# A fused cross-attention, delta-rule and feed-forward kernel: an earlier first rotary sum, key weights loaded in two halves, delta queries kept in PSUM, and value outputs scaled one instruction later

## The chip, the cores and the metric

The kernel runs on one core of one Trainium2 chip. The metric is the device time of one execution in microseconds (us); lower is better. The kernel before was run three times: 2641.53, 2645.44 and 2647.58 us, median 2645.44 us.

## The reference, cut to what matters

The input is x (16 x 64 tokens, 1024 wide) and a context (16 x 512 x 256). Three residual blocks follow each other, each behind a layer norm. All matrix products have about fp32 accuracy.

```python
# 1. latent cross-attention, 16 heads
q_hk  = (norm(x) @ Wq.T).reshape(B, S, H, 128)
q_big = rope(einsum('bshk,hkq->bshq', q_hk, w_kc_q))        # 768 wide per head
q_r   = einsum('bshq,hqr->bhsr', q_big, W_qr)               # 64 wide
kv_r  = rope(kv_c)                                          # the context, 256 wide
k_r   = einsum('bld,hdr->bhlr', kv_r, W_kr)
attn  = softmax(einsum('bhsr,bhlr->bhsl', q_r, k_r))
ctx   = einsum('bhsd,hkd->bhsk', attn @ kv_r, w_kc_kv)
x     = x + ctx @ Wo.T
# 2. DeltaNet over the 16-long axis, 16 heads of 128
q, k, v = (silu(conv4(norm(x) @ W)) for W in (Wq, Wk, Wv))
q, k  = l2norm(q) * d ** -0.5, l2norm(k)
o     = delta_rule(q, k, v, beta)       # S += k (beta (v - k S));  o = q S
o     = o * rsqrt(mean(o * o) + eps) * g_norm
x     = x + o @ Wo
# 3. three linear layers with relu
x     = x + W3 relu(W2 relu(W1 norm(x)))
```

## The kernel before

The 1024 tokens lie along the free axis and features along the 128 partitions. A weight or activation that must keep fp32 accuracy is held as two f16 tiles, a high part and the remainder (`whi`, `wlo`; `xnh`, `xnl`; `QR`, `QRL`), and a product is three f16 matmuls. ScalarE (ACT) makes the high part, VectorE (DVE) or GpSimd (POOL) the remainder. Five engine programs are written out by hand in stage order (`xa`, `xb`, `xo`, `dk`, `dq`, `dv`, `do`, `f1` to `f3`); they meet only at counting semaphores, and every engine executes its own list strictly in order. SBUF is one `arena` cut by hand into named regions that later stages reuse, so a load may have to wait for the last reader of what lay there.

**Query stage (`xa`).** It loops over 16 heads. TensorE (PE) projects the next head's query (`unit_mm`, L177), expands this head's query in three parts p of two chunks each (L553), and contracts the rotated chunks with the fp32 `wqr` (`qr_pe`, L511). Between L553 and L511 the rotation of part p is four products on DVE (`rotate`, L615: two per chunk, chunk k against a cosine table and against the other chunk's sine table) and two sums on POOL (`add`, L655). `add` waits for all four products of its part (`xc_rd`). POOL does, per head, `add(h,0)`, the remainder of the next expansion weights (L650), `add(h,1)`, the remainder of the next projection weights (`split_lo_scaled`, L163), `add(h,2)`. PE's `qr_pe(h,0)` stands between the second and the third expansion of the head; the next projection waits for the L163 remainder (`w_rdy`).

**From `xa` to `xb`.** During head 15 the four 512 KB pieces of the key weights are loaded into the region of the normed input, after its last use (`w_used` 16), and split by ACT (L721) and DVE (L725) in the middle of the head. The key tables `kcos`, `ksin` overlay those pieces, so they are loaded after the last split (`wk_lo` 4). After them come the context rotation (`kmul` on DVE L736 and L740, sum on POOL L1007, high part L958, remainder L745), the four absorbed query halves of batch 0 (`qa`, PE L796, ACT L952, DVE L995), the rotation of the context's second layout (`kmul(0,1)`), and then `batch(0)`: per tile r, scores (L810), maximum (L967), Exp (L930), weights (L938, L977), with the next batch's query halves and the value weights' split (L721, L725) in between.

**Residual stages (`xo`, `do`).** After the last chunk's square ACT runs a one-element Sqrt (`ln_root`, L328) which brings the table load, then the layer norm's steps.

**Delta queries (`dq`).** Per head: projection (L177); ACT splits the next weights (L158, L152) and takes the first tap (L1145); DVE adds three taps (L1159); ACT writes Silu into SBUF `sv` in (b t) order out of (t b) order (L1149, so the write steps 64 bytes), then the f16 copy `qdh` (L1355), the square `qsq` (L1356), and the high part of the previous head's masked products (L1345); DVE makes `qdl` (L1383) and the remainder of those products (L1375), and only then may PE overwrite bank 4 with this head's products (`prod_pe`, L1170, which waits for `p_lo`). PE runs gemm(h+1) between gemm(h) and prod(h).

**Delta values (`dv`).** Per step, DVE's list is: tap, remainder `WT[1]` (L1573), tap, remainder `OT[1]` (L1578), tap, weights' remainder (L167), the sum of output squares (L1591, L1593), `SVT[1]` (L1598), and last the scaling of the outputs in bank 4 (L1602), which waits for POOL's power (L1629). ACT copies the scaled outputs (`OT[0]`, L1554) before it splits the next weights (L136). PE's `out(h)` (L1170) waits for L1578 of the step.

Of the kernel before, what the change touches and what calls it, by code (L numbers as in the profile page):

```python
# [63 lines left out]
def build(nc, io):  # L64
    ctx = ExitStack()
    with ctx:
# [394 lines left out]
        xc_rd = sem("wide_query_rotated")  # L461
        y_sum = sem("rotary_sum")
# [11 lines left out]
        def xa_sp(e):  # L474
# [7 lines left out]
            load_wqr(e, 1, 1)  # L482
            e.wait_ge(w_rdy, 1)
# [43 lines left out]
        def xa_pe(e):  # L527
# [33 lines left out]
            for p in (1, 2):  # L561
                qr_pe(e, 15, 1, 7, p)

        def xa_act(e):
# [17 lines left out]
            def head(h, hs, i):  # L582
# [4 lines left out]
                if last:  # L587
                    for piece in range(4):
                        wk_hi_part(e, 0, piece)
                if not first:  # L590
                    qr(h - 1)
                if not last:
                    q(h + 1, 1 - hs)
            wide(0, 0, 0)
            q(0, 0)
            heads(e, head)
            qr(15)

        def xa_dve(e):
# [5 lines left out]
            def rotate(h, p):  # L605
# [4 lines left out]
                for k in range(2):  # L610
# [3 lines left out]
                    for dst, table in ((rt[p][2 * k], rcos[:, j, :]), (rt[p][2 * k + 1], rsin[:, other, :])):  # L614
                        ins = e.tensor_tensor(dst.rearrange("p (b s) -> p b s", s=S), x, bc(table, NB), ALU.mult)  # L615
                    ins.then_inc(xc_rd, 1)
# [6 lines left out]
            def head(h, hs, i):  # L623
                first, last = isinstance(h, int) and h == 0, isinstance(h, int) and h == 15
                rotate(h, 0)
                if last:
                    for piece in range(2):
                        wk_lo_part(e, 0, piece)
# [3 lines left out]
                if not last:  # L632
                    q(h + 1, 1 - hs)
                else:
                    for piece in (2, 3):
                        wk_lo_part(e, 0, piece)
# [4 lines left out]
            e.wait_ge(y_used, 47)  # L641
            kmul(e, 0, 0)
            qr(15)

        def xa_pool(e):
# [27 lines left out]
        wk = [[f16((64, 96)[a] + 8 * k, H * DC).rearrange("p (h d) -> p h d", d=DC) for k in range(2)] for a in range(2)]  # L673
        wkst = [[f32(80 + 4 * n, TOK) for n in range(4)], [f32(k, TOK) for k in (128, 132, 176, 180)]]
# [4 lines left out]
        kvst = [f32(156, TOK), f32(160, TOK)]  # L679
# [38 lines left out]
        def wk_hi_part(e, a, n):  # L718
            if n == 0:
                e.wait_ge(wk_ld[a], 64)  # L720
# [1141 lines left out]
```

## Time and profile before

The profiled execution took 2644.42 us, of which the span from the first to the last instruction is 2642.6 us.

| stage | stretch, us | length, us | PE busy, us | granted clock |
|---|---|---|---|---|
| first layer norm | 0 to 46.8 | 46.8 | 27.2 | 0.96 |
| query stage, heads 0 to 13 | 46.8 to 420 | 373.2 | 353.6 | 1.00 |
| heads 14, 15 and start of attention | 420 to 500 | 80.0 | 50.6 | 0.80 |
| attention | 500 to 926 | 426.0 | 418.8 | 0.99 |
| output projection and layer norm | 926 to 1121 | 195.0 | 184.4 | 0.96 |
| delta keys | 1121 to 1350 | 229.0 | 219.1 | 0.96 |
| delta queries | 1350 to 1566 | 216.0 | 194.7 | 0.97 |
| delta values | 1566 to 1771 | 205.0 | 199.0 | 0.99 |
| output projection, layer norm | 1771 to 1967 | 196.0 | 188.2 | 1.00 |
| feed-forward | 1967 to 2643 | 676.0 | 666.5 | 0.99 |

PE busy counts matmul time in the stretch; the granted clock is the mean share of full speed. What is missing between length and PE busy is what another engine, a transfer or a wait can cost.

### The profile page before, as it was taken

How to read it: one execution, taken by the hardware profiler on the slowest of the kernel's cores; microseconds unless marked ns; L12 is line 12 of the kernel's file. 1: busy time of each engine (PE TensorE's matmuls, PEld its weight loads, DVE VectorE, ACT ScalarE, POOL GpSimd, SP SyncE). 2: the span in 40 equal slices, each digit the busy share in tenths (PEclk: the TensorE clock that was granted, in tenths of full speed). 3: DMA queues.
4: the chain of work that ended last, by engine and by line, in shares of the span. 5: the costliest groups of instructions: out<-in, count | busy, mean ns of one | idle time of the engine just before them, and what ended most of it. 6: DMA issues, size and time to landing. Idle time of an engine off the chain costs nothing.

```text
span 2642.6 us, 39987 instructions
## 1 busy us (share of the span) xinstructions
PE 2502.1 (95%) x15441; PEld 1199.4 (45%) x15441; DVE 1304.5 (49%) x1575; ACT 969.2 (37%) x1235; POOL 852.0 (32%) x465
## 2 busy tenths in 40 slices
PE   6999997799999999989998999999989999999999
PEld 2333332455555544445544445554444444444444
DVE  5666667677777611267766657773142211111111
ACT  4222212566666511244455555552123322112111
POOL 4676767566677300110049015540020000000000
PEclk9999999799999999989999999999999999999999
DMA  3111112455555431111131216563111111111121
GB/s 132 34 51 48 36 51 91 117 119 116 114 116 116 83 127 50 40 36 46 45 60 40 56 36 118 115 119 78 52 35 48 55 49 48 56 48 49 55 72 63
DMA packets 275526, 186.17 MB, mean 70 GB/s; under 512 B 240513, under 2 KB 244609, under 8 KB 275329
## 3 DMA queue, kind: packets, MB, share of 16 engines
q1 hardware_dynamic: 257472, 181.84, 26.5%
q0 software_dynamic: 1088, 2.16, 0.5%
q10 hardware_dynamic: 16896, 1.18, 0.4%
q8 instruction: 51, 0.84, 0.1%
q14 instruction: 19, 0.15, 0.0%
HBM read 128.39 MB, written 6.42 MB: 51 GB/s over the span
## 4 chain that ended last, share of the span: by engine, by line
PE 67%; issue 12%; POOL 10%; DVE 6%; ACT 4%; DMA 1%; ACTq 0%; SPq 0%; POOLq 0%; DVEq 0%
PE ps L177 49%; PE ps L825 6%; PE ps L810 5%; POOL arena L655 5%; POOL arena L1623 2%; PE ps L1170 2%; PE ps L840 2%; PE ps L796 2%; DVE arena L1159 2%; POOL wlo L163 1%; POOL small L1629 1%; ACT arena L1149 1%; POOL arena L650 1%; DVE arena L615 1%; PE ps L300 1%
## 5 line engine op out<-in xcount | busy, mean ns | idle before, releaser
L177 PE MATMUL ps<-arena,whi 128*128 128x512 f16 x5120 | 1324.2, 381 | 32.1 <-DVE arena L375 17.2
L177 PEld LDWEIGHTS ps<-arena,whi 128*128 128x128 f16 x5120 | 493.9, 98 | 667.5 <-issue 70.7
L177 PE MATMUL ps<-arena,wlo 128*128 128x512 f16 x2560 | 765.5, 381 | 0.0
L167 DVE SCALAR_TENSOR_TENSOR wlo<-wst,whi 128x1024 f16<-128x1024 f32 x112 | 138.8, 1239 | 617.4 <-ACT whi L136 617.4
L177 PEld LDWEIGHTS ps<-arena,wlo 128*128 128x128 f16 x2560 | 251.3, 98 | 304.8 <-issue 4.9
L136 ACT ACTIVATE whi<-wst 128x1024 f16<-128x1024 f32 x112 | 118.2, 1056 | 717.9 <-PE ps L177 715.9
L655 POOL TENSOR_TENSOR arena<-arena 128x1024 f32<-128x1024 f32 x96 | 227.2, 2388 | 127.1 <-DVE arena L615 127.1
L615 DVE TENSOR_TENSOR arena<-ps,arena 128x1024 f32<-128x1024 f32 x192 | 221.4, 1216 | 89.2 <-PE ps L553 89.2
L810 PE MATMUL ps<-arena 128*128 128x512 f16 x768 | 186.2, 387 | 6.3 <-DVE consts_sb L977 4.1
L825 PE MATMUL ps<-arena 128*128 128x512 f16 x768 | 176.2, 379 | 0.5 <-DMA arena<-consts_sb 0.5
L1159 DVE SCALAR_TENSOR_TENSOR arena<-ps,vecs_sb,arena 128x960 f32<-128x960 f32 x144 | 165.1, 1146 | 12.1 <-DVE arena L1159 7.3
L350 POOL TENSOR_TENSOR arena<-arena 128x1024 f32<-128x1024 f32 x24 | 56.4, 2386 | 345.7 <-ACT arena L339 345.7
L1149 ACT ACTIVATE arena<-arena 128x1024 f32<-128x1024 f32 x48 | 94.0, 1959 | 179.0 <-DVE arena L1159 179.0
L1170 PE MATMUL ps<-arena 128*128 128x128 f16 (+1 forms) x1536 | 109.8, 225 | 35.6 <-DVE arena L1375 16.8
L553 PE MATMUL ps<-arena 128*128 128x512 f16 x576 | 132.5, 379 | 1.3 <-DVE arena L615 1.3
L930 ACT ACTIVATE ps<-ps,small 128x512 f32<-128x512 f32 x128 | 84.7, 662 | 115.5 <-DVE small L967 115.5
L1170 PEld LDWEIGHTS ps<-arena 128*128 128x128 f16 (+1 forms) x1536 | 98.4, 100 | 60.6 <-issue 37.3
L511 PE MATMUL ps<-arena 128*64 128x512 f32 x384 | 97.5, 630 | 29.9 <-POOL arena L655 29.9
L810 PEld LDWEIGHTS ps<-arena 128*128 128x128 f16 x768 | 71.5, 99 | 87.5 <-DVE consts_sb L977 5.0
L825 PEld LDWEIGHTS ps<-arena 128*128 128x128 f16 x768 | 72.8, 98 | 84.6 <-issue 1.6
L745 POOL TENSOR_TENSOR arena<-arena 128x1024 f16<-128x1024 f32 x30 | 63.8, 2127 | 122.0 <-ACT arena L958 122.0
L967 DVE TENSOR_REDUCE small<-ps 128x1 f32<-128x512 f32 x128 | 87.7, 685 | 3.9 <-PE ps L810 3.9
(130 smaller groups left out, 2358.8 us busy)
## 6 DMA issues: line engine op xcount, KB each, us to landing
wst<-wstream SPq DMA_DIRECT2D x160, 512.0 KB, 3.6
arena<-ctx SPq DMA_DIRECT2D x32, 512.0 KB, 3.9
arena<-abstream SPq DMA_DIRECT2D x16, 384.0 KB, 4.5
arena<-xT SPq DMA_DIRECT2D x8, 512.0 KB, 6.8
arena<-wk SPq DMA_DIRECT2D x8, 512.0 KB, 5.4
arena<-xT SPq DMA_DIRECT2D x1, 4096.0 KB, 12.6
out<-arena SPq DMA_DIRECT2D x8, 512.0 KB, 3.0
arena<-abstream SPq DMA_DIRECT2D x16, 192.0 KB, 2.4
```

What stands on the lines that cost most here:

```text
L136: e.activation(whi[:, s, :], wst[:, s, :], ACT.Copy, scale=W_SCALE).then_inc(w_hi, 1)
L167: e.scalar_tensor_tensor(out=wlo[:, s, :], in0=wst[:, s, :], scalar=W_SCALE, in1=whi[:, s, :], op0=ALU.mult, op1=ALU.subtract).then_inc(w_ ...
L177: mm = e.matmul(dst[:, c * HALF:(c + 1) * HALF], w, x[:, k0 + k, c * HALF:(c + 1) * HALF], start=(first and k == ks[0] and a == 0), stop=( ...
L511: mm = e.matmul(bank(6 + c)[R * k:R * k + R, :], wqr[hs][:, j * R:(j + 1) * R], rt[p][2 * k][:, c * HALF:(c + 1) * HALF], start=(p == 0), ...
L553: mm = e.matmul(bank(2 + 2 * k + c), w, x[:, c * HALF:(c + 1) * HALF], start=(a == 0), stop=(a == 2))
L615: ins = e.tensor_tensor(dst.rearrange("p (b s) -> p b s", s=S), x, bc(table, NB), ALU.mult)
L655: e.tensor_tensor(rt[p][2 * k], rt[p][2 * k], rt[p][3 - 2 * k], ALU.add).then_inc(y_sum, 1)
L810: mm = e.matmul(bank(2 + r % 4), QA[s][d][w][:, r * P:(r + 1) * P], KV[s][0][x][:, d * L:(d + 1) * L], start=(n == 0), stop=(n == 5))
L825: mm = e.matmul(bank(d), KV[s][1][w][:, c * DC + d * P:c * DC + (d + 1) * P], AT[g][x][:, c, :], start=(n == 0), stop=(n == 11))
L1149: e.activation(sv[0 if name == "dv" else par].rearrange("p (b t) -> p t b", t=T), yc.rearrange("p (t b) -> p t b", t=T), ACT.Silu).then_in ...
L1159: e.scalar_tensor_tensor(out=yc[:, DB * back:], in0=bank(2 * par, 2)[:, 0:n], scalar=convw[name][:, bass.ds(m * 4 + (3 - back), 1)], in1=y ...
L1170: mm = e.matmul(dst[:, cols], w[i][:, cols], x[j][:, cols], start=(a == 0), stop=(a == 2))
```

## The change

Five things are edited.

1. **Rotary sums.** The second chunk's two products change places, and the first of POOL's two sums waits for three products (`xc_h`) instead of four.
2. **Key weights.** The first half (two pieces of the old four, as four of 512 columns) gets staging of its own, is loaded at the start of the stage and before step 14, and is split in heads 1 and 14. Head 15 loads only the second half, its ACT split stands after the `QR` copy of head 14, and its DVE split behind the last products. The first set of key tables and the context are loaded ahead of these pieces; the second set of tables still overlays them and waits for their split (`wk_lo` 2). Two of batch 0's query halves are made inside `xa`, two behind the first scores tile; the next batch's first two halves move from tiles 0 and 1 to 2 and 3.
3. **Layer norm.** The one-element Sqrt moves ahead of the last chunk's square.
4. **Delta queries.** Silu writes into the projection's own PSUM banks instead of `sv`; Square comes before the f16 copy; the projection waits until `qdl` of two heads before is made.
5. **Delta values.** The scaling L1602 moves from the end of a step to behind the next step's first tap, and ACT's weight split moves ahead of the copy of the scaled outputs.

```diff
 # xa_sp
             load_wqr(e, 1, 1)
+            load_early(e, 0)
+            load_early(e, 1)
...
-            with e.Fori(1, 8) as i:
+            with e.Fori(1, 7) as i:
                 step(i * 2, 0)
                 step(i * 2 + 1, 1)
+            for n in (2, 3):
+                e.wait_ge(we_lo, n - 1)
+                load_early(e, n)
+            step(14, 0)
+            step(15, 1)
 # new helpers
+        def load_early(e, n):
+            e.dma_start(west[n % 2], io["wk"][0, :, n * HALF:(n + 1) * HALF]).then_inc(we_ld[n % 2], 16)
+        def early_hi(e, n):
+            e.wait_ge(we_ld[n % 2], 16 * (n // 2) + 16)
+            e.activation(wkv[0][:, n * HALF:(n + 1) * HALF], west[n % 2], ACT.Copy, scale=W_SCALE).then_inc(we_hi, 1)
+        def early_lo(e, n):
+            e.wait_ge(we_hi, n + 1)
+            e.scalar_tensor_tensor(out=wkv[1][:, cols], in0=west[n % 2], ..., in1=wkv[0][:, cols]).then_inc(we_lo, 1)
 # xa_pe, after the heads
-            for p in (1, 2):
-                qr_pe(e, 15, 1, 7, p)
+            qr_pe(e, 15, 1, 7, 1)
+            e.wait_ge(we_lo, 4)
+            e.wait_ge(q_lo, 16)
+            for q2 in range(2):
+                start_qa_pe(e, q2)
+            qr_pe(e, 15, 1, 7, 2)
 # xa_dve: rotate, head, end
+                    turns = ((rt[p][2 * k], rcos[:, j, :]), (rt[p][2 * k + 1], rsin[:, other, :]))
+                    for n, (dst, table) in enumerate(turns if k == 0 else turns[::-1]):
+                        if k == 1 and n == 0:
+                            ins.then_inc(xc_h, 1)
...
-                if last:
-                    for piece in range(2):
-                        wk_lo_part(e, 0, piece)
+                if isinstance(h, int) and h in (1, 14):
+                    for n in range(2):
+                        early_lo(e, 2 * (h // 14) + n)
...
-            e.wait_ge(y_used, 47)
+            e.wait_ge(y_used, 46)
             kmul(e, 0, 0)
+            wk_lo_part(e, 0, 2)
+            for q2 in range(2):
+                start_qa_dve(e, q2)
+            first_klo(e)
             qr(15)
+            wk_lo_part(e, 0, 3)
 # xa_pool
             def add(h, p):
-                e.wait_ge(xc_rd, (h * 3 + p) * 2 + 2)
+                e.wait_ge(xc_h, h * 3 + p + 1)
                 for k in range(2):
+                    if k:
+                        e.wait_ge(xc_rd, (h * 3 + p) * 2 + 2)
                     e.tensor_tensor(rt[p][2 * k], rt[p][2 * k], rt[p][3 - 2 * k], ALU.add).then_inc(y_sum, 1)
 # xb_sp
-            for n in range(4):
+            tables(0)
+            e.dma_start(kvst[0], io["ctx"][0, 0]).then_inc(kv_ld[0], 16)
+            for n in (2, 3):
                 e.dma_start(wkst[0][n], io["wk"][0, :, n * TOK:(n + 1) * TOK]).then_inc(wk_ld[0], 16)
-            e.wait_ge(wk_lo, 4)
+            e.dma_start(kvst[1], io["ctx"][1, 0]).then_inc(kv_ld[1], 16)
+            e.wait_ge(wk_lo, 2)
+            tables(1)
 # xb_pe, batch
-                    if r in (0, 4) and not last:
+                    turn = (2, 4) if first else (0, 4)
+                    if r in turn and not last:
...
+                    if first and r == 0:
+                        e.wait_ge(wk_lo, 2)
+                        e.wait_ge(qr_lo, 16)
+                        for q in (2, 3):
+                            start_qa_pe(e, q)
 # residual_act, chunk
+                if last and par:
+                    ln_root(e)
                 ln_square(e, z, m, par)
             pairs(e, KC, chunk, peel=1, peel_end=1)
-            ln_root(e)
 # conv_act
-            e.activation(sv[0 if name == "dv" else par].rearrange(...), yc..., ACT.Silu).then_inc(si, 1)
+            home = bank(2 * par, 2) if name == "dq" else sv[0 if name == "dv" else par]
+            e.activation(home.rearrange(...), yc..., ACT.Silu).then_inc(si, 1)
 # dq_pe, dq_act, dq_dve
+                if not (isinstance(h, int) and h < 2):
+                    e.wait_ge(q_l2, h - 1)
                 gemm_pe(e, "dq", h, par, xnh, xnl)
...
-                e.activation(qdh, sv[par], ACT.Copy).then_inc(q_h2, 1)
-                e.activation(qsq, sv[par], ACT.Square).then_inc(q_sq, 1)
+                e.activation(qsq, bank(2 * par, 2), ACT.Square).then_inc(q_sq, 1)
+                e.activation(qdh, bank(2 * par, 2), ACT.Copy).then_inc(q_h2, 1)
...
-                e.tensor_tensor(qdl, sv[par], qdh, ALU.subtract).then_inc(q_l2, 1)
+                e.tensor_tensor(qdl, bank(2 * par, 2), qdh, ALU.subtract).then_inc(q_l2, 1)
 # dv_dve, early(tap), and the end of the step
+                    if tap == 1 and has(h, 3):
+                        e.wait_ge(o_fc, h - 2)
+                        o = bank(4, 2).rearrange("p (g d) -> p g d", g=G8)
+                        e.tensor_tensor(o, o, bc(ofac, P, 2), ALU.mult).then_inc(o_sc, 1)
                     if tap == 1 and has(h, 2):
...
-                if has(h, 2):
-                    e.wait_ge(o_fc, h - 1)
-                    o = bank(4, 2).rearrange("p (g d) -> p g d", g=G8)
-                    e.tensor_tensor(o, o, bc(ofac, P, 2), ALU.mult).then_inc(o_sc, 1)
```

`start_qa_pe`, `start_qa_act` and `start_qa_dve` are the old query-half code for batch 0 with banks 0, 1, 6 and 7, and `first_khi`, `first_klo` the old high part and remainder of the first rotated context, in a region of their own.

## Rows read from the trace of the kernel before

**Rows 1.** Waits over the whole run: engine, line, releaser: total us, times, longest.

```profile
PE ps L511 <- POOL arena L655: 29.9, 19, 5.1
...
PE ps L1170 <- DVE arena L1375: 16.8, 8, 5.5
...
PE ps L1170 <- DVE arena L1578: 6.4, 12, 0.6
```

**Rows 2.** Busy time by stretch: length; PE, PEld, DVE, ACT, POOL busy; clock; DMA.

```profile
46.80:420.00 373.20, 353.60 (x1581) 138.56 (x1582) 234.70 (x205) 79.29 (x87) 253.63 (x115) 1.00 0.13 43
...
1350.00:1566.00 216.00, 194.71 (x1202) 96.37 (x1201) 140.69 (x125) 122.05 (x109) 95.79 (x60) 0.97 0.21 49
```

**Rows 3.** Timeline of one steady head: start, duration, engine, line; idle before, releaser.

```profile
300.34 1.04 PE L177 MATMUL ps<-arena,whi 128*128 128x512 f16 x4 [0.16 <-POOL wlo L163]
...
307.03 4.62 DVE L615 TENSOR_TENSOR arena<-ps,arena 128x1024 f32<-128x1024 f32 x4 [4.46 <-PE ps L553]
...
311.73 4.66 POOL L655 TENSOR_TENSOR arena<-arena 128x1024 f32<-128x1024 f32 x2 [4.43 <-DVE arena L615]
...
316.44 1.94 PE L511 MATMUL ps<-arena 128*64 128x512 f32 x8 [1.00 <-POOL arena L655]
...
323.50 2.15 POOL L163 TENSOR_TENSOR wlo<-wst,whi 128x1024 f16<-128x1024 f32 x1
...
325.70 1.04 PE L177 MATMUL ps<-arena,whi 128*128 128x512 f16 x4 [0.17 <-POOL wlo L163]
```

**Rows 4.** Timeline from head 15 into the attention.

```profile
429.63 11.25 POOL L655 TENSOR_TENSOR arena<-arena 128x1024 f32<-128x1024 f32 x4 [2.45 <-DVE arena L615]
...
434.00 4.67 DVE L725 SCALAR_TENSOR_TENSOR arena<-arena 128x1024 f16<-128x1024 f32 x2
...
448.98 4.60 DVE L615 TENSOR_TENSOR arena<-ps,arena 128x1024 f32<-128x1024 f32 x4
...
471.98 1.22 DVE L736 TENSOR_TENSOR arena<-arena 128x1024 f32<-128x1024 f32 x1
...
482.27 1.22 DVE L725 SCALAR_TENSOR_TENSOR arena<-arena 128x1024 f16<-128x1024 f32 x1
```

**Rows 5.** DMA issues by line: count, KB each, median us to landing.

```profile
arena<-kcos SPq DMA_DIRECT2D x2, 512.0 KB, 4.5
```

**Rows 6.** Timeline of two heads of the delta queries.

```profile
1485.83 2.13 PE L1170 MATMUL ps<-arena 128*128 128x128 f16 x24 [1.19 <-DVE arena L1375]
...
1498.83 1.61 PE L1170 MATMUL ps<-arena 128*128 128x128 f16 x24
...
1505.99 1.96 ACT L1149 ACTIVATE arena<-arena 128x1024 f32<-128x1024 f32 x1 [3.96 <-DVE arena L1159]
...
1511.08 1.23 DVE L1375 TENSOR_TENSOR arena<-ps,arena 128x1024 f32 x1 [0.79 <-ACT arena L1345]
...
1512.55 2.13 PE L1170 MATMUL ps<-arena 128*128 128x128 f16 x24 [1.08 <-DVE arena L1375]
```

**Rows 7.** Groups of instructions, 1121 to 1800: shapes, count | busy us, mean ns.

```profile
L1149 ACT ACTIVATE arena<-arena 128x1024 f32<-128x1024 f32 x48 | 94.0, 1959 | 179.0 <-DVE arena L1159 179.0
```

**Rows 8.** Line 1060 in both residual stages: ns min/median/max, first and last start.

```profile
L1060 DVE SCALAR_TENSOR_TENSOR arena<-ps,arena x16: 1224/1225/1225, 953.7 to 1954.5; 128x1024 f32<-128x1024 f32 x8, 128x1024 f32 x8
```

**Rows 9.** Timeline of one step of the delta values.

```profile
1665.04 2.55 POOL L1629 TENSOR_TENSOR small<-small 128x8 f32<-128x8 f32 x1 [6.06 <-DVE small L1593]
...
1667.63 1.23 DVE L1602 TENSOR_TENSOR ps<-ps,small 128x1024 f32<-128x1024 f32 x1 [1.53 <-POOL small L1629]
...
1668.77 1.21 DVE L1159 SCALAR_TENSOR_TENSOR arena<-ps,vecs_sb,arena 128x960 f32<-128x960 f32 x1
...
1673.35 1.51 PE L1170 MATMUL ps<-arena 128*128 128x128 f16 x24 [0.47 <-DVE arena L1578]
...
1678.79 2.55 POOL L1629 TENSOR_TENSOR small<-small 128x8 f32<-128x8 f32 x1 [5.98 <-DVE small L1593]
```

**Rows 10.** Timeline of ACT at the end of the first residual stage.

```profile
1108.87 1.28 ACT L328 ACT_TABLE_LOAD   x1
```

More of the change, by code:

```diff
@@ L625, in head @@
                 rotate(h, 0)
-                if last:
-                    for piece in range(2):
-                        wk_lo_part(e, 0, piece)
+                if isinstance(h, int) and h in (1, 14):
+                    for n in range(2):
+                        early_lo(e, 2 * (h // 14) + n)
                 if not first:
@@ new lines, in start_bank, with start_qa_pe, start_qa_act @@
+        def start_bank(q):
+            return bank((0, 1, 6, 7)[q])
+        def start_qa_pe(e, q):
+            d, half = START_PARTS[q]
+            for h in range(8):
+                for a, (w, x) in enumerate(((0, QR), (0, QRL), (1, QR))):
+                    mm = e.matmul(start_bank(q)[:, h * S:(h + 1) * S], wk0[half][w][:, h, d * P:(d + 1) * P],
+                                  x[:, half * 8 + h, 0:S], start=(a == 0), stop=(a == 2))
+            mm.then_inc(qa_mm, 1)
+        def start_qa_act(e, q):
+            d, half = START_PARTS[q]
+            if q == 0:
+                e.wait_ge(xc_rd, 96)
+            e.wait_ge(qa_mm, q + 1)
+            e.activation(QA[0][d][0][:, half * HALF:(half + 1) * HALF], start_bank(q), ACT.Copy,
+                         scale=1.0 / (W_SCALE * QR_SCALE)).then_inc(qa_hi, 1)
@@ L781, in qa @@
                 d, half = QA_PARTS[n]
-                if early == "start":
-                    if d:
-                        e.wait_ge(qa_lo, half + 1)
-                elif n == 3 and not early:
+                if n == 3 and not early:
                     e.wait_ge(cl_lo, b * 2 - 2)
@@ L861, in batch @@
                         cc(b * 2, 0, s, 0, first)
-            e.wait_ge(wk_lo, 4)
-            e.wait_ge(qr_lo, 16)
-            for q in range(4):
-                qa(0, 0, q, "start")
             batch(0, 0, first=True)
-            e.wait_ge(wk_lo, 8)
+            e.wait_ge(wk_lo, 6)
             with e.Fori(0, 7) as i:
@@ L890, in batch @@
                     total(b * 8 + r, r % 2)
-                    if r in (0, 1, 4, 5) and not last:
-                        qa(b + 1, 1 - s, (0, 1, 0, 0, 2, 3)[r])
+                    if first and r < 2:
+                        start_qa(e, r + 2)
+                    if r in ((2, 3, 4, 5) if first else (0, 1, 4, 5)) and not last:
+                        qa(b + 1, 1 - s, (0, 1, 0, 1, 2, 3)[r])
                     if first and r == 0:
@@ L1338, in head @@
                     prod_pe(e, h - 1, 1 - par)
-            pairs(e, H, head, peel=1)
+            pairs(e, H, head, peel=2)
         p_mm0 = sem("products_alone_ready")
```

120 lines of the change are left out of this document (74 added, 46 removed).

## The prediction

> **What bounds the kernel now.** I read the busy time by stage first. In the query stage PE works 353.6 of 373.2 us, in the delta queries 194.7 of 216.0 [rows 2]: PE sets the pace nearly everywhere, so an edit is worth only the PE idle time that it removes. Then the waits, for who ends those idle times: POOL's rotary sums (L655) hold L511 for 29.9 us, the delta queries' remainder (L1375) holds L1170 for 16.8, the delta values' (L1578) for 6.4 [rows 1]. The edits aim at these three and at the gap around head 15. Then one timeline of each place, because a wait that goes may uncover the next one within a microsecond.
>
> **Rotary sums.** A head lasts 325.70 - 300.34 = 25.36 us. The four products start at 307.03 and take 4.62, 1.155 each; the sums start at 311.73, take 4.66 for two, and PE, ready at 315.44, starts L511 at 316.44 [rows 3]. With three products the sums start at 310.58 and end at 315.24, 0.2 before PE comes: the 1.00 is gone. The next wait is L163 (0.17): it stands behind the second part's sums, which also start 1.155 earlier, while PE comes 1.00 earlier, so about 0.1 of it stays. Gain 1.1 per head. Bounds: 1.17 (both waits gone) and 0.55 (POOL, now back to back, keeps half of it). What newly runs side by side is a sum and the fourth product; the latter reads PSUM and one table. Fourteen heads, 0 to 13: 14 x 1.1 = **15.4** (7.7 to 16.4).
>
> **Early key halves.** ACT's four half copies and the four 256 KB loads cost nothing: they stand under ACT's and SP's wait for PE, and the load queued behind them (`load_w`) is wanted a head, 25 us, later; without that cover one would cost about its half of a 1.04 copy. DVE's four half remainders stand between the first and the second part of heads 1 and 14, while POOL sums. The row for that company: a full-width pair took 4.67 there, against 1.22 for one alone, and POOL's four sums took 11.25 instead of 4 x 2.33 = 9.32 [rows 4]. At half width that is up to 2.3 for DVE and 1.0 for POOL in a line that has 0.2 us to spare. Queued behind DVE's two are `qr` and the second part's products, then POOL, then L163, for which PE waits. Between 0 and 2.3 per head I take 1.5, as the pair's contended part will overlap with DVE's wait for PE: **-3.0** for two heads.
>
> **Head 15 and the opening.** Removed from DVE are two contended pairs, the one of 4.67 and another like it ahead of the last products, some 9.2 us; about 1.2 of that is taken by `qr`, which then waits for PE. So the last products end not at 448.98 + 4.60 = 453.58 but some 8 us earlier in the head's own frame. Before, `kmul(0,1)` followed at 471.98, 18.4 later [rows 4]. Now the line from those products is: POOL has left a weight remainder (2.15) and two sums (4.66), slowed by about 2.9 because `kmul(0,0)` and a key remainder run beside them (the same company as above, at 1.5 pairs), less 1.0 for the early start, then the context sum (about 2.3): 11.0. Then the high part on ACT (1.1), the remainder (1.2), `qr(15)` (1.2), the last key remainder (1.2): 15.7. Only that last remainder releases `tables(1)`, two loads of 512 KB, landing in 4.5 for one, 5.2 for the pair [rows 5]; DVE stands idle for them: 20.9. Net 8.0 + 18.4 - 20.9 = 5.5 earlier. What follows to the first Exp keeps its length. In `batch(0)` two more query halves are made (0.7 each on ACT and DVE) and the scores of tile 2 now stand behind such a half, about 1.0: 2.4 back. Net **+3.1**. Bounds: +14, if the tables came unnoticed and the gain were that of the first scores, and -3, if the 5.5 shrink to nothing and the additions stay.
>
> **Layer norm.** The Sqrt's table load of 1.28 [rows 10] changes places with the square on the same engine; the means' copy stands behind both either way. The square's statistics come 1.4 later, into an idle time that the copies on ACT set. **0**; if that cover were missing, 1.4 for each of two places.
>
> **Delta queries.** PE has a stall of 1.08 to 1.19 in every second head [rows 6]; the pair from 1485.83 to 1512.55 takes 26.72. The loop goes over two heads: PE's work of one (from product to product without a stall, 12.6 to 13.0) plus the chain from the end of gemm(h) to prod(h), about 13.8. In that chain ACT's Silu takes 1.96, and from its start to L1375 pass 5.09, so the three that follow take 1.04 each [rows 6]. All 48 Silus with that step of 64 bytes take 1959 ns [rows 7]; a contiguous one has no reason to exceed 1.06. Does the step cost as much in PSUM? No ACT row has it. The nearest is DVE's L1060, which reads PSUM contiguously in the first residual stage and with the same 64-byte step in the second, in 1224 to 1225 ns throughout [rows 8]. By that row I take 1.05; bounds 1.05 and 1.96, or more (a rival). With 1.05 the f16 copy, now behind the square, ends when it did, so L1383 ends when it did, and L1375 follows at once: the gain is the idle 0.79 before it [rows 6]. Per pair 0.8, seven pairs 5.6, and once more at the stage's end, where PE waits for the last of these chains: 6.4. That L1383 now reads one SBUF operand, not two, beside POOL's solve is worth a little: **+6.5** (-2 with 1.96, when the later copy costs 0.25 a pair; +9 if every stall goes). The new wait of the projection costs nothing: prod(h-2), ahead of it in PE's list, waits for the same count.
>
> The rows on the step can be held against the Trainium skill (Advanced Engine Details and Errata, Memory Cachelines): lines of 16 bytes in SBUF and 8 in PSUM, with a penalty when each access meets another line. The Silu's 1959 ns into SBUF agrees; L1060 from PSUM does not, so far as a DVE read can tell of an ACT write. By the rule this term would be -2, by the row +6.5.
>
> **Delta values.** A step lasts 1678.79 - 1665.04 = 13.75, and PE idles 0.47 of it at L1170. The loop is DVE's own: it idles 1.53 until POOL's power ends, scales (L1602, 1.23), then takes the tap (L1159, 1.21) [rows 9], and everything to the next power follows. With the tap inside that idle time the loop loses some 1.1, to 12.6, under PE's 13.3: PE's stall goes, and no more than that. ACT's order does no harm: the scaled outputs come no later than now. So the gain is the whole wait, **+6.4** in 12 steps [rows 1]; bounds 3 (if the tap's input, which needs the gemm's end, comes after the power) and 7.
>
> **Sum.** 15.4 - 3.0 + 3.1 + 0 + 6.5 + 6.4 = 28.4; 2644.4 - 28.4 = 2616.0 for the profiled execution's own time. The median of the runs is 1.0 above that: forecast **2617**.
>
> **Rivals.**
>
> *Silu is no faster in PSUM.* Each element lands 64 bytes from the last one, and that costs in PSUM what it costs in SBUF, 1959 ns. For it: the only ACT rows with this step [rows 7]; against: L1060 [rows 8]. The 6.5 turn into -2: 2617 + 8.5 = 2625.5. Chance 0.20. The Trainium skill's section on cachelines, named above, speaks for this case.
>
> *The heads keep half their stall.* For it: only 0.2 us of room, POOL being busy 254 of 373 us and each of its waits in sequence [rows 2]; against: every later row in the head moves by the same 1.155. 0.55 per head less: 2617 + 7.7 = 2625. Chance 0.12.
>
> *The opening gives nothing, or loses.* For it: the wait for the tables stays on DVE, and the first tiles carry more work. The term falls from +3.1 to -3: 2623. Chance 0.13.
>
> *The opening gives all of it.* The term rises to 14: 2617 - 11 = 2606. For it: the first scores come some 14 earlier; against: the Exp behind them waits for the second context layout. Chance 0.12.
>
> *Slower than before.* The place is the Silu into PSUM again: if the stepped write were served far slower than into SBUF, the chain of two heads would be the delta queries' bound. Each microsecond above 1.96 costs half of that in each of 15 heads and one at the end, 8.5 us in all. The other terms give 21.9, so it decides from (21.9 + 5.3) / 8.5 = 3.2 above, a Silu of 5.2 us; at 6.0 the time is 2644.4 - 21.9 + 34 = 2657. Nothing in the rows points there. Chance 0.03.
>
> **How the numbers follow.** The forecast with its own spread (2610 to 2622) has 0.40; the others as given. A measurement of this kernel tells changes above about 0.2%, 5.3 us. All cases but the last lie more than that below the median; two mishaps together would still give some 2633. Faster 0.95, same 0.02, slower 0.03. For 8 in 10 the range takes in 2606 with a little below, and on the other side two of the smaller cases at once: 2603 to 2633.
>
> **What would show it.** Heads of 24.2 to 24.3 us without the wait of L511; `kmul(0,1)` some 18 us earlier than at 471.98, with an idle time before it that a DMA ends; L1149 in the delta queries near 1.05 and pairs of about 25.9; steps of 13.2 to 13.3 in the delta values with no wait for L1578. The prediction is wrong if sums and fourth product slow each other (L655 above 2.33), if Silu stays at 1.96, or if the first attention batch takes over 4 us longer.

## The result, and the profile after

Before 2645.3 us (median; 2641.5 to 2647.6), after **2616.7 us** (2613.4 to 2617.2): ratio 0.9891, 95% interval 0.9873 to 0.9908. The forecast was 2617. The profiled execution took 2616.5 us with a span of 2614.7. The total agrees to 0.3 us; the terms do not, and they make up for one another.

Line numbers have moved: L511, L615, L650, L655, L725, L736, L930, L1149, L1170 and L1375 of the kernel before are L537, L652, L691, L698, L776, L789, L1017, L1238, L1259 and L1466 of the kernel after.

The waits of the kernel after, in the columns of [rows 1]:

```profile
PE ps L537 <- POOL arena L698: 11.1, 6, 3.1
PE ps L1259 <- DVE arena L1466: 6.9, 7, 3.0
```

The wait of PE's contraction for POOL's sums fell from 29.9 us in 19 places to 11.1 in 6, the delta queries' wait from 16.8 to 6.9, and the delta values' wait (6.4) is no longer there. The head that stands in [rows 3], in the timeline after:

```profile
293.74 0.55 PEld L177 LDWEIGHTS ps<-arena,whi 128*128 128x128 f16 x4 [0.99 <-POOL wlo L163]
300.43 4.62 DVE L652 TENSOR_TENSOR arena<-ps,arena 128x1024 f32<-128x1024 f32 x4 [4.42 <-PE ps L579]
303.99 4.66 POOL L698 TENSOR_TENSOR arena<-arena 128x1024 f32<-128x1024 f32 x2 [4.37 <-DVE arena L652]
308.77 1.94 PE L537 MATMUL ps<-arena 128*64 128x512 f32 x8
317.96 0.55 PEld L177 LDWEIGHTS ps<-arena,whi 128*128 128x128 f16 x4 [0.99 <-POOL wlo L163]
```

The sums start 3.56 behind the first product, no longer 4.70, and still take 4.66: the fourth product beside them slows nothing. L537 has no idle time before it; the head lasts 317.96 - 293.74 = 24.22. The two half remainders of head 1, on VectorE and POOL:

```profile
79.27 4.62 DVE L652 TENSOR_TENSOR arena<-ps,arena 128x1024 f32<-128x1024 f32 x4 [4.30 <-PE ps L579]
82.84 5.10 POOL L698 TENSOR_TENSOR arena<-arena 128x1024 f32<-128x1024 f32 x2 [4.26 <-DVE arena L652]
83.81 4.69 DVE L479 SCALAR_TENSOR_TENSOR arena<-arena 128x512 f16<-128x512 f32 x2
89.68 1.94 PE L537 MATMUL ps<-arena 128*64 128x512 f32 x8 [2.07 <-DVE arena L659]
```

At half width the two take 4.69, as much as the full-width pair of [rows 4] (4.67); PE then waits 2.07 for the split queued behind them. The opening, against [rows 4]; L691, L650 before, is POOL's remainder of head 15's expansion weights ("head 15's split"), from which I count. First two more rows of the kernel before, then the kernel after:

```profile
417.89 1.65 POOL L650 TENSOR_TENSOR arena<-arena 128x768 f16<-128x768 f32 x1
479.24 0.66 ACT L930 ACTIVATE ps<-ps,small 128x512 f32<-128x512 f32 x1
```

```profile
406.11 2.08 POOL L691 TENSOR_TENSOR arena<-arena 128x768 f16<-128x768 f32 x1
428.75 9.13 DVE L652 TENSOR_TENSOR arena<-ps,arena 128x1024 f32<-128x1024 f32 x8
452.38 1.21 DVE L776 SCALAR_TENSOR_TENSOR arena<-arena 128x1024 f16<-128x1024 f32 x1
453.99 1.07 SPq L839 DMA_DIRECT2D arena<-ksin  x1
460.72 1.23 DVE L789 TENSOR_TENSOR arena<-arena 128x1024 f32<-128x1024 f32 x1 [7.13 <-DMA arena<-ksin]
467.97 0.66 ACT L1017 ACTIVATE ps<-ps,small 128x512 f32<-128x512 f32 x1
```

L789, the rotation of the second context layout, comes 11.3 earlier than before, not 18, and a DMA ends 7.13 of idle time ahead of it. The Silus, grouped by line and shape, and one head of the delta queries against [rows 6, 7]:

```profile
L1238 ACT ACTIVATE arena<-arena x32: 1917/1962/1979, 1138.9 to 1751.1; 128x1024 f32<-128x1024 f32 x32
L1238 ACT ACTIVATE ps<-arena x16: 1027/1028/1029, 1343.4 to 1538.6; 128x1024 f32<-128x1024 f32 x16
```

```profile
1474.39 1.03 ACT L1238 ACTIVATE ps<-arena 128x1024 f32<-128x1024 f32 x1 [3.96 <-DVE arena L1248]
1478.56 1.23 DVE L1466 TENSOR_TENSOR arena<-ps,arena 128x1024 f32 x1
1480.04 2.10 PE L1259 MATMUL ps<-arena 128*128 128x128 f16 x24 [0.27 <-DVE arena L1466]
```

The same step of 64 bytes costs 1028 ns in PSUM and 1962 in SBUF; L1466 follows at once (0.79 of idle time before), and PE's stall of 1.08 to 1.19 is 0.27. Two steps of the delta values, by busy time of each engine:

```profile
1654.56:1680.64 26.08, 26.08 (x194) 14.74 (x192) 20.63 (x21) 15.71 (x15) 15.07 (x11) 1.00 0.62 126
```

PE has no idle time at all there: 13.04 a step, from 13.75.

To compare kernels without what differs from one execution to the next ahead of the query stage (the first rotary product starts between 53.5 and 55.9 us, before, after and in the experiments alike), I take differences of starts within each profiled run: first rotary product to first Exp (A), first Exp to last Exp (B), first Silu of the delta queries to the first of the delta values (C), the delta values' first Silu to their last (D), and from there to the end (E). Left out is the stretch from the last Exp to the first Silu of the delta queries, of whose work only the layer norm is edited: 444.4 before, 444.1 after, 439.1 to 444.4 in all. Each experiment ran beside its own runs of the kernel before, with medians of 2644.4 to 2645.8.

| kernel | A | B | C | D | E | median |
|---|---|---|---|---|---|---|
| before | 425.7 | 430.3 | 225.0 | 205.2 | 858.5 | 2645.3 |
| after | 412.9 | 431.3 | 211.6 | 196.2 | 863.5 | 2616.7 |
| rotary_alone | 409.1 | 430.3 | 222.0 | 205.2 | 861.2 | 2627.8 |
| opening_alone | 431.1 | 431.5 | 224.5 | 205.3 | 861.2 | 2649.4 |
| silu_psum | 427.2 | 430.3 | 212.5 | 205.2 | 860.4 | 2637.0 |
| square_first | 428.2 | 430.4 | 224.5 | 205.2 | 858.4 | 2646.1 |
| gram_halves | 428.7 | 430.5 | 218.2 | 205.2 | 858.7 | 2645.5 |
| values_alone | 428.2 | 430.4 | 224.9 | 196.2 | 863.8 | 2638.7 |
| sqrt_back | 411.9 | 431.8 | 211.6 | 196.2 | 863.6 | 2616.2 |
| lows_later | 409.0 | 431.4 | 211.6 | 196.2 | 863.5 | 2611.9 |
| tables_sooner | 407.4 | 431.4 | 211.7 | 196.2 | 859.4 | 2608.4 |
| both_moves | 402.7 | 431.5 | 211.5 | 196.2 | 863.3 | 2607.5 |
| spread | 402.5 | 431.5 | 211.7 | 196.2 | 859.4 | 2604.6 |

Kernels with the same code in a stage show how much a single trace can be trusted there: A varies by 3 us, C by up to 3, E by 5, B and D by some tenths. In A it is the clock of the first head: from 62 to 69 us it is 0.76 or 0.77 in opening_alone, silu_psum, square_first, gram_halves, values_alone and spread, and 1.00 in the others. So 16.6 for rotary_alone compares like with like. In C the 222.0 of rotary_alone has its 3 us in the hand-over to the delta values (from the Silu of head 14 on), where PE's clock is at 1.00 in that trace and at 0.92 in that of before.

### The profile page after: what moved, and what is told of

It reads as the page before. It is cut to its first block, busy times and chain, and to the rows that moved or that the text cites. A ratio compares the mean times of both kernels' runs of the same rounds, so it can differ in the third digit from the quotient of the medians.

```text
span 2614.7 us, 39976 instructions
## 1 busy us (share of the span) xinstructions
PE 2499.4 (96%) x15441; PEld 1199.5 (46%) x15441; DVE 1307.3 (50%) x1577; ACT 953.3 (36%) x1237; POOL 849.7 (32%) x465
## 4 chain that ended last, share of the span: by engine, by line
PE 76%; POOL 7%; issue 7%; DVE 5%; ACT 3%; DMA 0%; ACTq 0%; SPq 0%; POOLq 0%; DVEq 0%
PE ps L177 56%; PE ps L914 6%; PE ps L899 6%; POOL arena L698 5%; PE ps L1259 3%; PE ps L883 2%; PE ps L929 2%; DVE arena L652 1%; POOL wlo L163 1%; DVE arena L1248 1%; POOL arena L691 1%; PE ps L300 1%; PE ps L537 0%; PE ps L309 0%; DMA arena<-xT 0%
## 5 line engine op out<-in xcount | busy, mean ns | idle before, releaser
L652 DVE TENSOR_TENSOR arena<-ps,arena 128x1024 f32<-128x1024 f32 x192 | 221.3, 1216 | 88.6 <-PE ps L579 88.5
L698 POOL TENSOR_TENSOR arena<-arena 128x1024 f32<-128x1024 f32 x96 | 226.0, 2376 | 114.3 <-DVE arena L652 114.3
L1017 ACT ACTIVATE ps<-ps,small 128x512 f32<-128x512 f32 x128 | 84.7, 662 | 116.3 <-DVE small L1053 116.2
L1259 PE MATMUL ps<-arena 128*128 128x128 f16 (+1 forms) x1536 | 107.3, 222 | 19.2 <-ACT arena L1305 7.9
L1259 PEld LDWEIGHTS ps<-arena 128*128 128x128 f16 (+1 forms) x1536 | 97.1, 99 | 41.2 <-issue 19.2
L537 PE MATMUL ps<-arena 128*64 128x512 f32 x384 | 96.2, 623 | 15.3 <-POOL arena L698 11.1
L1238 ACT ACTIVATE arena<-arena 128x1024 f32<-128x1024 f32 x32 | 62.7, 1961 | 109.8 <-DVE arena L1248 109.8
L1148 DVE SCALAR_TENSOR_TENSOR arena<-ps,arena 128x1024 f32<-128x1024 f32 (+1 forms) x16 | 19.6, 1224 | 140.9 <-PE ps L177 140.9
```

The costliest lines, as they stand in the source:

```text
L537: mm = e.matmul(bank(6 + c)[R * k:R * k + R, :], wqr[hs][:, j * R:(j + 1) * R], rt[p][2 * k][:, c * HALF:(c + 1) * HALF], start=(p == 0), ...
L1017: e.activation(bank(2 + r % 4), bank(2 + r % 4), ACT.Exp, bias=nmax[:, par:par + 1], accum_out=rsum[:, par:par + 1]).then_inc(exd, 1)
L1259: mm = e.matmul(dst[:, cols], w[i][:, cols], x[j][:, cols], start=(a == 0), stop=(a == 2))
```

## The experiments

**The rotary edit by itself**, in the kernel before (the exchange of the second chunk's products is left out here).

```
-    e.wait_ge(xc_rd, (h * 3 + p) * 2 + 2)
+    e.wait_ge(xc_h, h * 3 + p + 1)
     for k in range(2):
+        if k:
+            e.wait_ge(xc_rd, (h * 3 + p) * 2 + 2)
```

> The kernel before with the rotary edit alone (the first sum waits for three products). The prediction's theory: 14 heads at 1.1 us, 15.4 in all, so 2630; heads of 24.2 to 24.3 us and no wait of PE's turns for POOL's sums. The trace of the changed kernel bears it out for heads 2 to 13 (1.13 a head). Rival: the third product and the first sum now share time on VectorE and POOL, and what the heads gain is lost where head 15 gives over to the attention, which still waits for its own chain of weights and tables; then 10 or less, 2635 to 2637.

2627.8 us (2623.8 to 2629.7), ratio 0.9935 [0.9921, 0.9948]: 16.7 by the medians, 16.6 in stage A. Heads 2 to 13 last 24.20 to 24.23 in place of 25.34 to 25.37. The rival falls: from head 15's split to the first Exp it takes 61.8 us in place of 61.3, so hardly anything is lost there.

**The early key halves and the opening by themselves**: the kernel after with the four other edits undone.

> The changed kernel with the rotary edit, the layer norm's order, the delta query edit and the delta value edit all undone, so that only the early key halves in heads 1 and 14 and the new opening of the attention are left. The prediction's theory: minus 3.0 for the halves, plus 3.1 for the opening, so nothing, 2644 to 2646. What the changed kernel's trace suggests: minus 5 to 6 for the halves, plus 2 for the opening, so slower, 2648 to 2650. Rival: with heads of 25.4 us, where PE waits 1 us in each for POOL, the halves find more room, and the opening gives its full 11 us; then 2638 to 2642.

2649.4 us, ratio 1.0023 [1.0014, 1.0032]: 4.9 slower by the medians. Alone, this part of the change loses. Its rotation of the second layout waits for the same DMA (7.51 us).

**The half remainders moved** behind the third turn of heads 1 and 14, in the kernel after (a turn is the rotation of one part on VectorE).

```
     rotate(h, 0)
-    if isinstance(h, int) and h in (1, 14):
-        for n in range(2):
-            early_lo(e, 2 * (h // 14) + n)
     ...
     rotate(h, 2)
+    (the same three lines)
```

> The changed kernel with the two half-width remainders of heads 1 and 14 on DVE behind the third turn of the head and no longer behind the first; all else as changed. Theory: where they stand, both run against POOL's rotary sum and take 2.35 us each in place of about 1.1 alone, and the second turn waits 4.7 us behind them, so that head 1 lasts 27.4 us and head 14 some 3 longer than the 24.2 of the others. Behind the third turn DVE idles 5.4 us; they fit in it, both heads go back to 24.2 to 24.8, and the kernel is 4 to 6 us faster than the changed one (2611 to 2613). Rival: the cost lies in ACT's early halves or in the loads, or the sums on POOL lose as much in the new place; then heads 1 and 14 stay over 26.5 and the median within 1.5 us of 2616.7.

2611.9 us, ratio 0.9876 [0.9861, 0.9891]; stage A is 3.9 shorter, and the head that took 26.91 takes 24.36. So the place was the cost. Of the 3.9, head 1 gives 3.0: the pair takes 4.69 behind the third turn too, but VectorE had nothing else to do there. Head 14 gives little, since the first turn of head 15 follows close behind.

**The tables asked for sooner**, in the kernel after.

```
     wk_lo_part(e, 0, 2)
+    wk_lo_part(e, 0, 3)
     for q2 in range(2):
         start_qa_dve(e, q2)
     first_klo(e)
     qr(15)
-    wk_lo_part(e, 0, 3)
```

> The changed kernel with the last key remainder on DVE moved ahead of the first query remainders of batch 0 (from behind the last rotary split), so that the tables that overwrite its staging are asked for some 6 us sooner; all else as changed. Theory: the rotation of the second context block waits for these tables (7.13 us idle, ended by the DMA), and ACT's first Exp stands in order behind it; then the rotation starts near 454 in place of 460.7, the first Exp 5 to 7 us sooner, and the kernel is 4 to 6 us faster (2611 to 2613), less 1.1 for the first scores that wait behind the moved remainder. Rival: batch 0 has another limit within reach (the weights of the second kind asked for behind the tables, the query halves of its r2); then batch 0 lasts longer by what it starts sooner, and the median stays within 1.5 us of 2616.7.

2608.4 us (2600.8 to 2610.7), ratio 0.9866 [0.9851, 0.9881]. The timeline of VectorE, ScalarE and the DMA queue there:

```profile
444.31 4.50 DVE L776 SCALAR_TENSOR_TENSOR arena<-arena 128x1024 f16<-128x1024 f32 x2
449.20 0.43 SPq L839 DMA_DIRECT2D arena<-ksin  x1
454.01 1.23 DVE L789 TENSOR_TENSOR arena<-arena 128x1024 f32<-128x1024 f32 x1 [1.74 <-DMA arena<-ksin]
461.26 0.66 ACT L1017 ACTIVATE ps<-ps,small 128x512 f32<-128x512 f32 x1
```

The wait falls from 7.13 to 1.74, stage A is 5.5 shorter, and stage B stays at 431.4: the first batch eats nothing. What bounded the opening was the transfer that the last remainder lets go. Of the 5.5, some 3.4 come from the earlier request. The rest comes from the landing: the tables are there 5.2 behind the end of the last remainder (448.81), not 7.1. In the three traces with this move they land 4.8 to 5.2 behind it, in the four without it 6.2 to 7.5; why is not shown.

**The delta query edit by itself**, in the kernel before (its two waits are left out here).

```
+    home = bank(2 * par, 2) if name == "dq" else sv[...]
-    e.activation(sv[...], yc, ACT.Silu)
+    e.activation(home, yc, ACT.Silu)
     ...
-    e.activation(qdh, sv[par], ACT.Copy)
-    e.activation(qsq, sv[par], ACT.Square)
+    e.activation(qsq, bank(2 * par, 2), ACT.Square)
+    e.activation(qdh, bank(2 * par, 2), ACT.Copy)
```

> The kernel before with the delta query edit alone (Silu into PSUM, Square ahead of Copy, the two waits that guard the banks). The prediction's theory: 0.8 us for each pair of heads, 6.5 in all, so 2638.9. What the trace of the changed kernel suggests in its place: 0.8 to 0.85 a pair in the steady pairs, but about 4.6 more in the fourth head, where a weight remainder of 5.40 us on DVE became one of 2.45, and 3.1 more where the delta values begin; if these belong to this edit, 11 to 12 in all, 2633 to 2635. Rival: they belong to the different timing of the whole changed kernel; then the gain stays at 6 to 7.

2637.0 us (2629.6 to 2637.6), ratio 0.9960 [0.9947, 0.9974]. Stage C is 12.5 shorter in its trace: 4.6 up to the Silu of head 4 (counted from 0; the text above calls it the fourth), 4.2 in the five pairs behind it, 3.7 at the hand-over to the delta values. So the 4.6 come with this edit. The median lies between the two forecasts. The medians differ by 8.4; the ratio's interval is 7 to 14 us.

**Square ahead of Copy, the Silu in SBUF**, in the kernel before: the two lines on ACT change places, nothing more.

> The kernel before with one part of the delta query edit alone: ACT makes the Square ahead of the f16 copy, the Silu still lands in SBUF. If the gain of the whole edit (12.5 us in its stage, of which 4.6 in the fourth head and 0.84 in each later pair) comes from the shorter Silu (1.03 in place of 1.96), this kernel gains nothing: the copy ends 1 us later, the remainder L1383 behind it too, and pairs stay at 26.7 or grow to 27.5; time 2645 to 2651. Rival: the order of the two is what sets PE's products free, whatever the Silu takes; then pairs fall to about 26.0 and the time to 2634 to 2638.

2646.1 us, ratio 1.0002 [0.9993, 1.0011]; later pairs stay at 26.8. The order gains nothing, the shorter Silu does. The other half, PSUM with the copy first, wasn't tried: ACT's square and VectorE's subtraction would then read one bank at the same time.

**One POOL product in two halves**, in the kernel before.

```
-    then(e.tensor_tensor(sA, sA, bc(rk, T, 2), ALU.mult))
+    for part in (slice(0, 4), slice(4, 8)):
+        then(e.tensor_tensor(sA[:, part], sA[:, part],
+                             bc(rk, T, 2)[:, part], ALU.mult))
```

> The kernel before with one POOL product of the solve (L1297, 128x2048, 4.52 us) made in two halves. Theory: a VectorE instruction with two SBUF operands that starts during a POOL instruction stands until that POOL instruction ends and then takes its own 1.08; in the kernel before, L163 starts 0.2 us into L1297 and takes 5.40, which costs the fourth delta query head some 4 us. With halves of some 2.3 L163 should take about 3.2 to 3.4 us, ending 1.08 behind the first half, and the delta queries be 2 us shorter. Rival: the two engines share the bandwidth for as long as both work; then L163 still takes over 5 us, since POOL goes on with the second half.

The stretch in the kernel before, then with halves (start, duration, engine, line):

```profile
1400.69 4.52 POOL L1297 TENSOR_TENSOR arena<-arena 128x2048 f32<-128x2048 f32 x1
1400.89 5.40 DVE L163 TENSOR_TENSOR wlo<-wst,whi 128x1024 f16<-128x1024 f32 x1 [3.26 <-ACT wst L152]
```

```profile
1400.22 5.66 POOL L1298 TENSOR_TENSOR arena<-arena 128x1024 f32<-128x1024 f32 x2
1401.29 2.38 DVE L163 TENSOR_TENSOR wlo<-wst,whi 128x1024 f16<-128x1024 f32 x1 [3.37 <-ACT wst L152]
```

Before, POOL's product ends at 1405.21 and L163 at 1406.29, 1.08 behind it. With halves L163 ends at 1403.67, some 2.2 us before POOL's second half ends: it slips in between the two, and the second half takes 3.22 where the first took 2.37. So VectorE stood still until POOL's instruction was over, and POOL's next one waited in turn; shared bandwidth would have kept L163 above 5. The same holds of all 18 rows of L163 above 1.6 us (1.65 to 5.53) in the delta queries of before, after and the six kernels with a part of the change or of the solve altered (rotary_alone, opening_alone, silu_psum, square_first, gram_halves, values_alone): each ends 1.08 or 1.09 behind the end of the POOL instruction in which it began. (It came 1.07 into the first half, not 0.2; from 0.2 in it would have taken 3.25.) The median, 2645.5, ratio 0.9994 [0.9984, 1.0004], can't tell 2 us; the row does. The Silu of head 4 comes 53.2 us behind that of head 0 in place of 56.1: what L163 lost in length the head gained. Stage C is 6.8 shorter in this trace, but some 4 of that lie in the hand-over, with the clock at 1.00 as in rotary_alone.

**The delta value edit by itself**, in the kernel before (its order on ACT, and the old place of the scaling, are left out here).

```
     def early(tap):
+        if tap == 1 and has(h, 3):
+            (wait for the factor, scale the output: L1602)
```

> The kernel before with the delta value edit alone (the scaling of an output behind the next step's second tap, and the order of two evictions on ACT). The prediction's theory: steps of 13.2 to 13.3 us in place of 13.75, 6.4 in all, so 2639. What the changed kernel's trace suggests: steps that alternate near 13.1 and 12.95, 9.0 in all, 2636.4. Rival: a part of the 9.0 comes from the delta queries' end, which hands over two heads in other states of their buffers; then this one gives 6 to 7 and no more.

2638.7 us, ratio 0.9979 [0.9969, 0.9988]. Stage D is 9.0 shorter, all of it from this edit, so the rival falls; the medians show 5.8, the ratio's interval 3 to 8. E has 5.3 more in this trace. Of these 0.7 are the edit's own: from the last Silu to the first residual it takes 26.0 us in every kernel with this edit and 25.35 in every one without. The rest is the clock's (next experiment).

**The Sqrt put back** behind the last square, in the kernel after.

```
-    if last and par:
-        ln_root(e)
     ln_square(e, z, m, par)
 pairs(...)
+ln_root(e)
```

> The changed kernel with the Sqrt on the dummy column back behind the last Square, as before the change; all else as changed. Theory: ahead of the last Square the table load (1.28 us) and the Sqrt (0.20) hold that Square back 1.2 us, PE's last sums run behind it at the lower clock (8 of them take 1.08 us in place of 0.64), and the layer norm ahead of the feed-forward lasts 14.84 us from its last residual to the next gemm in place of 12.62, with about 2 us more lost at the lower clock behind it. Then this kernel is 3 to 4 us faster than the changed one (2613), its last Square follows the residual at once, and that stretch is back near 12.6. Rival: the clock there falls from one run to the next by chance and the place of the Sqrt does nothing; then the median stays within 1 us of 2616.7, and the stretch is 12.6 or 14.8 by the clock, whatever the order.

2616.2 us, ratio 0.9896 [0.9881, 0.9911]. My theory falls: E stays at 863.6. Across all the traces, the time from the last residual to the first gemm behind a layer norm takes 12.6 us where the clock is granted in full, and where it falls to its lower level during the norm's sparse matmuls 14.2 to 14.4 with the Sqrt behind the square, 14.84 with it ahead. The same kernel shows both (before: 14.40 at the first norm, 12.62 at the second). In the kernel after, the second:

```profile
1923.30 1.28 ACT L328 ACT_TABLE_LOAD   x1
1924.71 1.04 ACT L289 ACTIVATE arena<-arena 128x1024 f32<-128x1024 f32 x1
1925.80 1.08 PE L300 MATMUL ps<-arena,consts_sb 128*32 128x256 f32 x8 [1.71 <-ACT arena L289]
```

Eight matmuls take 1.08 there, and 0.64 in the kernel before at the same place, with the Sqrt behind them:

```profile
1956.84 0.64 PE L300 MATMUL ps<-arena,consts_sb 128*32 128x256 f32 x8 [0.45 <-ACT arena L289]
```

The order is worth at most 0.4; what lets the clock fall in one execution and not in the next is open.

**Both moves together**, the half remainders and the tables.

> The changed kernel with both moves at once: the early half-width remainders behind the third turn, and the last key remainder ahead of the first query remainders. Theory: the two lie in different stretches and add up: 4.8 and 6 to 8 off 2616.7, so 2603 to 2606, which beats both kernels. Rival: the early start is eaten where the two meet, since a shorter head 14 brings head 15's chain of weight transfers to the fore; then no better than 2608.

2607.5 us (2600.5 to 2611.4), ratio 0.9868 [0.9852, 0.9883]. The median lies between the theory's and the rival's. In stage A the two add up, 10.2 against 3.9 + 5.5; in this trace E has the slow norm (14.83), which tables_sooner had not (12.60).

**The same, with head 14's remainders spread**, one behind the second turn and one behind the third.

> The changed kernel with the last key remainder ahead of the first query remainders, the early remainders of head 1 behind its third turn, and those of head 14 spread, one behind the second and one behind the third turn. Theory: each half-width remainder then meets at most one POOL sum and an idle time of VectorE of 2.3 us or more, head 15 starts some 2 us sooner than with both behind the third turn (where the pair took 4.67), and the time is 2602 to 2606, at least 1 us under the kernel with both moves. Rival: behind the second turn the remainder holds up the query split that PE's next turn waits for; then it is equal to or slower than that kernel, 2607 or more.

2604.6 us (2598.4 to 2606.3), ratio 0.9842 [0.9828, 0.9855], the fastest here and 12 under the kernel after. Each remainder takes 1.93 in place of half of 4.67, and from head 15's split on POOL to the first Exp it takes 53.5 us against 55.4. Stage A is the same all the same, 402.5 and 402.7: PE's clock was at 0.50 from 64.0 to 67.4 us, in the first head, which lasts 25.80 in place of 24.15. Whether the spreading beats both_moves is thus not shown; that both beat the kernel after is.

## Why the prediction was right, and which steps were not

**Rotary sums**: 15.4 forecast; 16.6 alone, and each steady head 1.13 shorter where 1.1 was said. Right, and so was the reason: L698 keeps its 2.33 each. The rival that the heads keep half of their stall falls.

**Early key halves**: -3.0 forecast at 1.5 a head; 3.9 came back in lows_later, and the spreading at head 14 gave 1.9 more, so some -5.8, beyond the 2.3 a head taken as the bound. The step "the pair's contended part will overlap with DVE's wait for PE" is too kind: the split that PE waits for is queued behind the pair. The Trainium skill (SBUF — State Buffer, Who interferes with whom) says that a VectorE instruction with two SBUF inputs and a POOL instruction that reads SBUF exclude each other, and that of two that contend the one issued first keeps the shared port while the other is blocked. The traces agree: L163 ends 1.08 behind POOL's end each time. It also explains why half the width cost as much as the whole: in head 1 the two remainders end at 85.74 and 88.49, each some 0.55 behind the end of one of POOL's two sums (85.19 and 87.95), so the second waited out a whole sum.

**The opening**: +5.5 and -2.4 forecast. This is the step that failed. Up to the first Exp the gain was nothing: from head 15's split on POOL to there 61.3 us before, 61.9 after, 61.6 in lows_later. Two parts of the working were off. "Some 8 us earlier": the last products end 437.88 - 406.11 = 31.8 behind that split, from 453.58 - 417.89 = 35.7, only 3.9 earlier (5.8 in spread, where head 14 leaves nothing over); with the remainders gone, VectorE waits for PE's turns (3.52 before the split at 427.61) where it had worked. And from the products to the rotation it took 22.8, not 20.9, since the tables came 7.1 behind their release, not 5.2. The additions cost less than 2.4, 1.0 in stage B. In all -1.6 in place of +3.1, or +0.3 without the 1.9 that head 14 leaves to it: the rival "the opening gives nothing, or loses" is what happened, and its reason, the wait for the tables, is what tables_sooner shows. Halves and opening together come to -5.5 so; opening_alone measured -4.9.

**Layer norm**: 0 forecast; 0, or -0.4 where the clock falls.

**Delta queries**: +6.5 forecast; 12.5 to 13.4 in the traces. The steady pairs are as worked out: 26.0 in place of 26.8, 0.84 on average for the five pairs from head 4 on, and the Silu 1.03 where 1.05 was taken. The rival of the Silu falls. The Trainium skill (Advanced Engine Details and Errata, Memory Cachelines) says of PSUM that every two consecutive elements should be contiguous for best throughput, and names matmuls as what suffers. ScalarE's write, with 64 bytes from one element to the next, does not show it: 1028 ns there, against 1962 in SBUF. What the sum lacked is one collision. Ahead of head 4 L163 fell 0.2 us into a POOL product and took 5.40, and the Silu of head 4 came late; then PE ran dry for 5.5, and the clock of the 59 us around it was 0.94. In the kernel after:

```profile
1386.53 3.69 POOL L1385 TENSOR_TENSOR arena<-arena 128x2048 f32<-128x2048 f32 x1
1388.85 2.45 DVE L163 TENSOR_TENSOR wlo<-wst,whi 128x1024 f16<-128x1024 f32 x1 [2.55 <-ACT wst L152]
```

With the shorter Silus L163 comes sooner, into the last 1.37 of the POOL product ahead of that one, and takes 1.37 + 1.08 = 2.45. In silu_psum, where it takes 2.45 too, the Silu of head 4 so gains 4.6 at once (1.7 by the earlier start of L163, 2.95 by its length), and the clock stays at 1.00. With 5 x 0.84 that is 8.8, and the medians of the edit alone say 8.4. The other 3 to 4 us of the traces lie at the hand-over, where PE waited 4.69 before and 2.98 after; rotary_alone and gram_halves have as much without this edit, so how much of it is the edit's stays open.

**Delta values**: +6.4 forecast; 9.0 in stage D, less the 0.7 lost behind it, and 5.8 by the medians. The mechanism was right; the floor was not: PE's own work in a step is 13.04, not 13.3, which was read from a step with a stall in it. In the kernel before, with the L1170 of [rows 9] that waits until 1673.35:

```profile
1664.48 0.59 PE L177 MATMUL ps<-arena,wlo 128*128 128x512 f16 x2
1664.91 1.50 PE L1170 MATMUL ps<-arena 128*128 x24
1672.30 0.59 PE L177 MATMUL ps<-arena,wlo 128*128 128x512 f16 x2
```

Without a wait L1170 starts 0.43 behind the start of the two matmuls ahead of it, with the wait 1.05 behind. The stall costs 0.62, where the view shows 0.47 of idle time: the 0.16 by which the records overlap otherwise is lost too.

**The end**: 5.0 lost in E, which no term had. 0.7 of it belongs to the delta values' edit. The rest is the norm's clock (2.2 in that norm, 2.2 at the lower clock behind it, in the first products of the feed-forward), and kernels of either order of the Sqrt show it or not. The second norm is slow in five of the seven traces with the delta value edit and in two of the six without it; one execution each is too few to say whether that edit favours it.

So, in the profiled runs: A -12.8 (forecast -17.9), B +1.0 (+2.4), C -13.4 (-6.5), D -9.0 (-6.4), E +5.0 (0), and +1.5 ahead of A; together -27.7 of the -27.9 by which the spans differ. That the total was right is luck: a failed opening, dearer key halves and a slow norm were paid for by a collision that went away and by two terms that gave more than was said.

## What to carry to other kernels

When a serial chain is shortened, ask which transfer its last link releases, and move the link: one instruction moved ahead gave 5.5 us in its stage, where the whole rearrangement of the opening had given nothing. Look for long single instructions in the trace and ask whether they stood still: a two-operand VectorE subtraction of 5.40 us where its sisters take 1.23 stood behind POOL, and where that happens moves with every change of timing. And compare stages by starts within one run; a total that agrees proves none of its terms.

## What the runs showed of the hardware

- A VectorE subtraction of two SBUF operands and a POOL instruction exclude each other by whole instructions: L163 ended 1.08 us behind the end of POOL's product both when that was 4.52 long and when it was cut, and so in all 18 rows above 1.6 us.
- The write step that costs ScalarE 1962 ns in SBUF costs 1028 in PSUM, no more than ScalarE's contiguous copies from PSUM (L606, L610 and L1446: median 1024).
- The granted clock at a layer norm falls at one place and not at another, and at the same place in one trace and not in the next: 12.6 us from the last residual to the next gemm, or 14.2 to 14.84.
